# Attention scores from two float16 parts on the two halves of TensorE's rows, with the sums copied by ScalarE

### Which function is being tuned?

```python
x = x + 0.5 * ffn(layernorm(x), w_gate, w_up, w_down)
x = x + attention(layernorm(x), w_q, w_k, w_v, w_o)
x = x + 0.5 * ffn(layernorm(x), w_gate, w_up, w_down)

def attention(x, w_q, w_k, w_v, w_o):
    q, k, v = (heads(x @ w.T) for w in (w_q, w_k, w_v))   # 16 heads of 16
    q, k = apply_rope(q, cos, sin), apply_rope(k, cos, sin)
    att = softmax(einsum('bqhd,bkhd->bhqk', q, k) / sqrt(16))
    return einsum('bhqk,bkhd->bqhd', att, v).reshape(b, s, 256) @ w_o.T
```

### What does the change do?

Queries and keys are split into two float16 parts, and three products of parts (48 rows) replace six. To keep the parts in float16's range the query and key weights are scaled on the chip by powers of two, found from the norms of the weight columns; the exponential's scale, now read from a tile, takes the factor back. The 48 rows are laid out twice, on rows 0 and 64, so that a matmul of 128 columns on one half of the rows takes the place of four of 32 columns; the keys are halved between the two. On TensorE's queue a visit now holds one shifted tile on one half, two score matmuls, one on each half, and one shifted tile on the other half; half a weighing (256 of the 512 queries) follows each visit. ScalarE instead of VectorE copies the sums and the totals, the totals' turn goes through the ring of three exponential banks, the exponentials' buffer has 16 tiles instead of 8, and the division moves to GpSimd in the stage behind attention. The number of loads for queries and of stores for the shift grows from 10 to 16 a unit.

```diff
-NP = 3
-Q_RUNS = [(0, 0, 3), (3, 0, 2), (5, 0, 1)]
-K_RUNS = [(0, 0, 1), (1, 0, 1), (2, 0, 1), (3, 1, 1), (4, 1, 1), (5, 2, 1)]
-ROWS = HD * 6
+NP = 2
+Q_RUNS = [(0, 0, 2), (2, 0, 1)]
+K_RUNS = [(0, 0, 1), (1, 0, 2)]
+ROWS = HD * 3
+LANE = P // 2
+HALF_KEYS = TOK // 2
...
+                for k in range(KE):
+                    mm = pe.matmul(ps[:], ones[:], squares[:, k, :], start=(k == 0), stop=(k == KE - 1))
...
+        if scale:
+            @block.gpsimd
+            def _(g):
+                for i in range(2):
+                    w = m.w_qkv[:, :, i * E:(i + 1) * E]
+                    g.tensor_tensor(w, w, m.qk_scale[:, i:i + 1].unsqueeze(1).to_broadcast([P, KE, E]), ALU.mult)
...
-        def third(engine, c, j):
-            engine.wait_ge(s_p1, J * c + j + 1)
-            engine.tensor_tensor(parts[:, j, 2, :], rest[:, j, :], parts[:, j, 1, :],
...
+        QUADS = KT // 4
+        PAIRS = 16
+        TURN = 14
+        RING = KT + 1
...
-        probs = sb("probs", [P, 8, QB])
...
+        probs = sb("probs", [P, 16, QB])
...
+        LANE_ROWS = (0, LANE)
+        Q_LOADS = 16 * 2 * len(Q_RUNS)
+        Q_EXP_LOADS = Q_LOADS + 16 * 2 * 4
+        K_LOADS = 16 * 2 * len(K_RUNS)
...
+                for lane, base in enumerate(LANE_ROWS):
+                    for row, first, n in K_RUNS:
+                        sp.dma_start(keys[base + row * HD:base + (row + n) * HD, slot, :],
+                                     k_parts[h, first:first + n, :, lane * HALF_KEYS:(lane + 1) * HALF_KEYS]
+                                     ).then_inc(s_keys[slot], 16)
...
+                for base in LANE_ROWS:
+                    for row, first, n in Q_RUNS:
+                        sp.dma_start(buffer[base + row * HD:base + (row + n) * HD, slot, :],
+                                     q_parts[h + j // NQB, j % NQB, first:first + n, :, :]).then_inc(sems[slot], 16)
...
         @block.gpsimd
...
+                g.tensor_tensor(shift[:, 0:QT], neg[:], unit_part[:], ALU.mult).then_inc(s_scaled, 1)
+                g.wait_ge(s_scaled, 2 * u + 2)
+                g.tensor_tensor(shift[:, QT:2 * QT], scaled[:], shift[:, 0:QT], ALU.subtract).then_inc(s_parts, 1)
...
         @block.tensor
         def _(pe):
-            def score(u, n, slot, key_slot):
...
-            def shifted(u, t, slot, key_slot):
...
-            def weigh(u, g, vslot):
...
-            def finish(u, slot, reduced):
...
+            def score(p, lane, r, k):
+                i, c = p // 4, p % 4
+                row = LANE_ROWS[lane]
+                return pe.matmul(ps_max[:, p % 2, lane * 512:(lane + 1) * 512],
+                                 q_max[row:row + ROWS, r, i * P:(i + 1) * P],
+                                 keys[row:row + ROWS, k, c * 512:(c + 1) * 512],
+                                 start=True, stop=True, tile_position=(row, 0))
+            def shifted(u, t, r, k):
+                wait(pe, s_emptied, passed(u, place(t) - 2))
+                row = LANE_ROWS[t % 2]
+                pe.matmul(ps_exp[:, place(t) % 3, :], keys[row:row + ROWS + SHIFT, k, t // 2 * P:(t // 2 + 1) * P],
+                          q_exp[row:row + ROWS + SHIFT, r, :],
+                          start=True, stop=True, tile_position=(row, 0)).then_inc(s_filled, 1)
+            def visit(u, t, p, r, k, k_max):
+                shifted(u, t, r, k)
+                if k_max is not None:
+                    wait(pe, s_reduced, PAIRS * (u + 2) + p - 1)
+                    score(p, 1, r, k_max)
+                    score(p, 0, r, k_max).then_inc(s_scored, 1)
+                shifted(u, t + 1, r, k)
+            def weigh(u, q, part, vslot):
+                lo, hi = {"all": (0, QB), "left": (0, QB // 2), "right": (QB // 2, QB)}[part]
+                if part != "right":
+                    pe.wait_ge(s_emptied, passed(u, place(4 * q + 3)) + 1)
+                for i in range(4):
+                    t = 4 * q + i
+                    mm = pe.matmul(ps_sum[32 * i:32 * i + VW, lo:hi], vh[:, vslot, key_tile(t), :],
+                                   probs[:, t % 16, lo:hi], start=(q == 0),
+                                   stop=(q == QUADS - 1 and part == "right"),
+                                   tile_position=(0, 32 * i))
+                if part != "left":
+                    mm.then_inc(s_weighted, 1)
+            def finish(u, k, bank):
+                pe.wait_ge(s_sums, u + 1)
+                pe.wait_ge(s_emptied, passed(u + 1, k - 2))
                 for i in range(QT):
...
+                    for s in range(0, P, STRIP):
+                        mm = pe.matmul(ps_exp[s:s + STRIP, bank, i * (HD + 1):(i + 1) * (HD + 1)],
+                                       sums[:, i * P + s:i * P + s + STRIP], pick[:],
+                                       start=True, stop=True, tile_position=(0, s))
+                mm.then_inc(s_filled, 1)
...
+            def step(h, u, r, k, uses, k_before, k_max, key_uses):
+                first = isinstance(u, int) and u == 0
                 pe.wait_ge(s_q_exp[r], Q_EXP_LOADS * (uses + 1))
...
+                if k_max is not None:
+                    pe.wait_ge(s_q_max[r], Q_LOADS * (uses + 2))
+                    pe.wait_ge(s_keys[k_max], K_LOADS * key_uses)
+                for g in range(QUADS):
+                    visit(u, 4 * g, 2 * g, r, k, k_max)
+                    if g == 2:
+                        pe.wait_ge(s_vh, h + 1)
+                        wait(pe, s_sums, u)
+                        weigh(u, 0, "all", k)
+                    elif g > 2:
+                        weigh(u, g - 2, "right", k)
+                    elif not first:
+                        weigh(u - 1, QUADS - 2 + g, "right", k_before)
+                    if 4 * g + 2 == TURN and not first:
+                        finish(u - 1, TURN, TURN % 3)
+                    visit(u, 4 * g + 2, 2 * g + 1, r, k, k_max)
+                    if g > 1:
+                        weigh(u, g - 1, "left", k)
+                    elif g == 0 and not first:
+                        weigh(u - 1, QUADS - 1, "left", k_before)
...
+            def copy_sums(u):
+                a.wait_ge(s_weighted, QUADS * (u + 1))
+                a.copy(sums[:], ps_sum[:]).then_inc(s_sums, 1)
+            def copy_total(u, k, bank):
+                a.wait_ge(s_filled, passed(u + 1, k) + 1)
+                a.copy(m.y[:, u, :, :].rearrange("p i d -> p (i d)"),
+                       ps_exp[:, bank, 0:QT * (HD + 1)]).then_inc(s_emptied, 1)
...
             def unit(u):
+                first = isinstance(u, int) and u == 0
                 for t in range(KT):
-                    a.wait_ge(s_shifted, KT * u + t + 1)
+                    if t == TURN and not first:
+                        copy_total(u - 1, TURN, TURN % 3)
+                    a.wait_ge(s_filled, passed(u, place(t)) + 1)
                     if t % 4 == 0:
-                        wait(a, s_weighted, GROUPS * u + t // 4 - 1)
-                    a.activation(probs[:, t % 8, :], ps_exp[:, EXP_BANK[t % 4], :], ACT.Exp, scale=0.25).then_inc(s_exp, 1)
+                        wait(a, s_weighted, QUADS * u + t // 4 - 3)
+                    a.activation(probs[:, t % 16, :], ps_exp[:, place(t) % 3, :], ACT.Exp,
+                                 scale=m.exp_scale[:]).then_inc(s_emptied, 1)
+                    if t == 4 and not first:
+                        copy_sums(u - 1)
...
-            def copy_sums(u):
-                v.wait_ge(s_weighted, GROUPS * (u + 1))
-                v.wait_ge(s_turned, u + 1)
-                v.tensor_copy(sums[:], ps_sum[:]).then_inc(s_sums, 1)
-            def add_groups(u, slot):
...
-            def invert(u):
...
-            def divide(u):
...
             def negate(u, slot):
                 v.wait_ge(s_reduced, PAIRS * (u + 1))
-                wait(v, s_shift, u)
+                wait(v, s_parts, u)
                 v.tensor_reduce(neg[:], maxes[:, slot, :, :], AX.X, ALU.max, negate=True).then_inc(s_neg, 1)
-                v.tensor_reduce(shift[:, 0:QT], maxes[:, slot, :, :], AX.X, ALU.max, negate=True).then_inc(s_neg, 1)
-            def maximum(u, slot, pair, done=None):
+            def maximum(u, slot, pair):
...
-                for n in range(PAIRS):
-                    v.wait_ge(s_scored, PAIRS * u + n + 1)
-                    v.tensor_reduce(maxes[:, slot, n // 4, n % 4:n % 4 + 1], ps_max[:, max_slot(u, n, slot), :],
+                for p in range(PAIRS):
+                    v.wait_ge(s_scored, PAIRS * u + p + 1)
+                    v.tensor_reduce(maxes[:, slot, p // 4, p % 4:p % 4 + 1], ps_max[:, p % 2, :],
                                     AX.X, ALU.max).then_inc(s_reduced, 1)
-                    if n == TURN + 1 and more:
+                    if p == 1 and more:
...
-                    if n == TURN + 3 and more:
+                    if p == 5 and more:
                         transposed_shift(u - 1, 1 - slot, pair + slot - 1)
```

(191 more changed lines are left out.)

106 lines of the change are left out of this document (39 added, 67 removed).

### What did one profiled run look like?

One profiled execution on the slowest core, in us unless ns is written; L12 is line 12 of the kernel. 1 busy time (PEld: TensorE's weight loads), 2 busy tenths in 40 slices (PEclk: granted clock), 3 DMA queues, 4 the chain that ended last, 5 costly groups with the idle time before them and its releaser, 6 DMA issues. The chain is left out here.

```text
span 3672.4 us, 127510 instructions
## 1 busy us (share of the span) xinstructions
PE 3521.8 (96%) x48066; PEld 1568.3 (43%) x48066; DVE 3202.0 (87%) x4457; ACT 2427.8 (66%) x4597; POOL 464.8 (13%) x508
## 2 busy tenths in 40 slices
PE   4999979999999999999999999999999999997999
PEld 3665513333333333333333333333333333335666
DVE  7997669998999899989998998999899999984887
ACT  1222537887888788877887887788787888783222
POOL 5554610000000000000000000000000000002554
PEclk9999969999999999999999999999999999999999
DMA  2000220000000000000000010000000000000000
GB/s 87 0 0 0 103 59 12 19 9 20 9 20 11 19 9 19 10 19 11 19 10 19 10 20 10 18 11 17 19 11 20 9 19 11 11 7 1 13 16 17
DMA packets 62663, 66.50 MB, mean 18 GB/s; under 512 B 13264, under 2 KB 60112, under 8 KB 60880
## 3 DMA queue, kind: packets, MB, share of 16 engines
q1 hardware_dynamic: 62416, 62.82, 6.6%
HBM read 45.74 MB, written 16.78 MB: 17 GB/s over the span
## 5 line engine op out<-in xcount | busy, mean ns | idle before, releaser
L1045 DVE TENSOR_REDUCE at_maxes<-at_ps_max 128x1 f32<-128x1024 f32 x2048 | 2410.3, 1218 | 260.8 <-PE at_ps_max L864 244.2
L991 ACT ACTIVATE at_probs<-at_ps_exp 128x512 f32<-128x512 f32 x4096 | 2222.9, 595 | 625.0 <-PE at_ps_exp L875 526.8
L875 PE MATMUL at_ps_exp<-at_q_exp,keys 98*32 98x512 bf16 x16384 | 1251.0, 381 | 29.7 <-issue 22.5
L864 PE MATMUL at_ps_max<-keys,at_q_max 96*32 96x512 bf16 x16384 | 1124.1, 385 | 30.4 <-DMA at_q_max<-q_parts 19.1
L887 PE MATMUL at_ps_sum<-at_probs,vh 128*32 128x512 f32 x8192 | 1061.9, 594 | 1.0 <-ACT at_probs L991 1.0
L875 PEld LDWEIGHTS at_ps_exp<-at_q_exp,keys 98*32 98x32 bf16 x16384 | 424.6, 96 | 845.6 <-ACT at_probs L991 572.2
L864 PEld LDWEIGHTS at_ps_max<-keys,at_q_max 96*32 96x32 bf16 x16384 | 353.7, 96 | 645.4 <-DVE at_maxes L1045 378.8
L830 POOL TENSOR_TENSOR at_shift<-at_neg,at_shift 128x4 bf16<-128x4 f32 x128 | 25.4, 199 | 2778.2 <-DVE at_shift L1037 2778.2
L887 PEld LDWEIGHTS at_ps_sum<-at_probs,vh 128*32 128x32 f32 x8192 | 246.9, 109 | 211.2 <-ACT at_probs L991 69.7
L400 PE MATMUL ffn_ps_gu<-w_gu,ffn_x_turned 128*128 128x352 f32 x1024 | 334.3, 470 | 2.8 <-ACT ffn_x_turned L457 2.8
L467 ACT COPY ffn_h_turned<-ffn_ps_h 128x512 f32<-128x512 f32 x64 | 37.5, 585 | 362.0 <-PE ffn_ps_h L420 362.0
(11 more groups left out here) (105 smaller groups left out, 1562.1 us busy)
## 6 DMA issues: line engine op xcount, KB each, us to landing
keys<-k_parts SPq DMA_DIRECT2D x96, 128.0 KB, 4.4
at_q_exp<-at_shift_t SPq DMA_DIRECT2D x512, 0.5 KB
q_parts<-pj_parts SPq DMA_DIRECT2D x16, 384.0 KB, 2.6
k_parts<-pj_parts SPq DMA_DIRECT2D x16, 384.0 KB, 2.6
at_q_max<-q_parts SPq DMA_DIRECT2D x128, 48.0 KB
at_q_exp<-q_parts SPq DMA_DIRECT2D x128, 48.0 KB
x<-in_x SPq DMA_DIRECT2D x4, 1024.0 KB, 11.6
at_q_max<-q_parts SPq DMA_DIRECT2D x128, 32.0 KB
```

Source lines behind the costliest of these rows:

```text
L864: mm = pe.matmul(ps_max[r:r + STRIP, max_slot(u, pair, slot), (n % 2) * 512:(n % 2 + 1) * 512], q_max[0:ROWS, slot, i * P + r:i * P + r + ...
L875: mm = pe.matmul(ps_exp[r:r + STRIP, EXP_BANK[t % 4], :], keys[0:ROWS + SHIFT, key_slot, t * P + r:t * P + r + STRIP], q_exp[0:ROWS + SHIF ...
L991: a.activation(probs[:, t % 8, :], ps_exp[:, EXP_BANK[t % 4], :], ACT.Exp, scale=0.25).then_inc(s_exp, 1)
L1045: v.tensor_reduce(maxes[:, slot, n // 4, n % 4:n % 4 + 1], ps_max[:, max_slot(u, n, slot), :], AX.X, ALU.max).then_inc(s_reduced, 1)
```

### How long did it take before?

| what | value |
| --- | --- |
| time, median of 3 | 3675.12 us (3674.5 to 3683.85) |
| the profiled execution | 3674.21 us, span 3672.4 us |
| TensorE busy | 3521.8 us, 96% of the span |
| VectorE busy | 3202.0 us, 87% |
| ScalarE busy | 2427.8 us, 66% |
| GpSimd busy | 464.8 us, 13% |
| mean granted clock of TensorE | 0.984 |

### What was predicted before the run?

The prediction took VectorE to bound attention at about 19.2 us a unit, ScalarE close behind. From 3675 us it took 245 saved in attention and added 10 outside: 3440 us, range 3375 to 3575.

### Did it help?

The kernel now needs 6.7% less time.

The changed kernel takes 3430.96 us (median of 4, 3429.5 to 3434.09) against 3677.57 us for the kernel before on the same chip (median of 4, 3674.5 to 3683.85): a ratio of 0.9329, 95% interval 0.9312 to 0.9345. The profiled execution has a span of 3427.7 us, 244.7 us less than before.

What follows compares the result with a forecast made beforehand.

Steps and rivals of the forecast that it cites:

- The other stages: Outside attention: the bound on the weights, their scaling and the division on GpSimd add some 10 us, by a guess.
- That step: In attention, VectorE becomes the limit at about 19.2 us a unit, ScalarE close behind with 17.4 us of exponentials.
- TensorE's need: In attention, about 14.5 us a unit: scores and shifted scores fall from 13.9 to about 7 us, weighing stays 6.9.
- The third taken off for coupling: In attention, a third off the at most 365 us, for coupled engines, head changes and ends; about 245 us left.
- The saving: In attention, a unit at 19.2 instead of 22.1 us; 126 units save 365 us at most.
- The way to a slower kernel: In attention, TensorE 75% busy holds the clock at 1.2 GHz: 28 us a unit, about 4450 us; slower had 0.07.
- The other rival: In attention, row halves don't overlap: TensorE needs about 21.5 us a unit, time near 3650 us; no separate chance given.
- The copy of the sums on ScalarE: In attention, ScalarE gets two copies, of sums and totals, estimated under 1 us a unit; VectorE loses them.

### Why the forecast of the time was right and its reasons only in part

**The forecast.** It named 3440 us, and 3431 us was measured, a gain of 6.7%. Attention was to give 245 us, and from the first reduction to the last exponential it gave 244. The other stages were to cost some 10 us, a guess, and cost none that can be seen: that is most of the 9 us between the two.

**Main cause: the two halves of the rows overlap, and TensorE stops being the limit.** Before the change TensorE spent 20.7 of a unit's 21.9 us on matmuls, by the distances between their starts. (A unit is the attention work of one head and 512 queries.) With the scores on two halves, a shifted tile and a score matmul start at the same time (both at 1715.48 us in the trace), and a visit of four matmuls and half a weighing takes 1.11 us. With both halves contracted in one product, so that the same number of matmuls in the same order can't overlap, it took 1.54 us and the kernel 4123 us, 12% slower than before the change. So the rest of the change without the overlap would have lost time; the overlap of the halves is what pays. The Trainium skill, "TensorE: Matmul & The Clock Gate", section "Part 3: Packing small matmuls — row/col tiling", says that matmuls on distinct row groups run concurrently, with starts some 4 ns apart; the trace agrees, with starts less than 0.01 us apart.

**Where the gain stops: ScalarE, not VectorE.** The forecast made VectorE the new limit at 19.2 us a unit, with ScalarE close behind at 17.4 us of exponentials and under 1 us of copies. That step failed. The unit takes 19.95 us, and ScalarE is the busiest engine, 97% from 600 to 2800 us against VectorE's 93%. The step had taken the exponential's cost from the kernel before (0.54 us of busy time each), but the change also reads the scale from a tile instead of a constant, and exponentials then start 0.58 to 0.59 us apart. With the scale written as a constant and nothing else changed, they started 0.49 us apart and the kernel took 3345.5 us, 85 us less. With VectorE's reductions made 128 ns shorter each, the time stayed at 3426 us and VectorE waited instead. The diff showed the tile as an operand; counted as a cost, 32 x 0.59 = 18.9 us and two copies of 0.8 us make 19.7 us, above VectorE's 19.2, and would have named the right engine. The Trainium skill, "ScalarE: Activation LUTs", section "What ACT_TABLE_LOAD costs", says that each pointer operand adds about 93 ns to an activation; the trace agrees, with 0.09 to 0.10 us between the intervals.

**TensorE's need was undersized.** The forecast gave it 14.5 us a unit. A visit of 1.11 us makes 17.8 us for 16 visits, and the turn of the sums comes on top (0.46 us, the duration of those matmuls in the trace): about 18.2 us, an estimate. Half a weighing was taken as half of 0.86 us, but it takes 0.57 to 0.58 us, and another 0.30 us pass between the start of the last of a visit's four matmuls and that of the weighing, where 0.21 had been counted. So all three engines stand within about 10% of the unit's 19.95 us, and no single one has much to give back: with ScalarE relieved, a unit came down by 0.65 us to 19.30 us.

**The third taken off for coupling was near, by luck.** The forecast took a third off the gain because engines of nearly equal load wait for each other; that stood for 0.95 us a unit over VectorE's 19.2, so 20.15 us, and 19.95 was measured. But VectorE was busy 2055 of 2200 us, which is 18.6 us a unit, and not 19.2: the waits come to 1.3 us. Of these, 0.65 us went with the constant scale. The 0.9 us that were left then (a unit of 19.30 us, VectorE busy 2100 of 2200 us, 18.4 us) may be the coupling that was meant; no run takes them apart. The scale's cost, which the forecast didn't have, was met by a VectorE that needed less than it said. The saving was also counted from 22.1 us a unit, the value of one window, where the mean of the stage is 21.90.

**The way to a slower kernel.** A granted clock of 0.50 was given as the strongest danger, from a stretch of the kernel before in which TensorE was 72% busy and the mean clock 0.69. That mean mixes two levels: read in pieces, the clock was 1.00 up to 460 us, 0.50 from 480 to 520 us, after TensorE had been busy only 4.4 of 20 us, and 1.00 again from 540 us on. The danger didn't come: in the changed kernel the clock is 0.98 to 1.00 from 540 to 3000 us, with TensorE busy 95% of the time. It did come in a kernel that differs only in the rows used: with all score matmuls on rows 0 to 63 the clock stayed at 0.50 all through attention and the kernel took 6664 us. The other rival, halves that don't overlap, was priced at 21.5 us a unit and 3650 us (its own terms, 126 times 0.6 us less a third, and the 10 us, give nearer 3635). Measured with both halves in one product it is 25.4 us a unit and 4123 us: half a weighing took 0.57 instead of 0.43 us there too, and a visit's four matmuls 0.97 instead of 0.87.

**The copy of the sums on ScalarE.** The forecast counted it as under 1 us with the copy of the totals, and the two take 0.59 and 0.22 us. With that copy alone put back on VectorE, behind its fourth reduction, the kernel took 3499 us, 68 us more, although ScalarE is the limit. At that place the next weighing has to wait for the copy: TensorE stood 0.8 us a unit for it, and the unit grew by 0.5 us. So the place alone may account for the loss; how the copy would do at another place in VectorE's order wasn't tried.

### What carries over to other kernels?

When a change lifts one engine out of the way, price every operand that it alters on the engines next in line: a scale read from a tile instead of a constant cost 85 us here, a quarter of what the whole change with a constant scale gains over the kernel before (331 us). A constant can only replace it where its value is known when the kernel is built. Take the cost of a piece of a group of matmuls from a trace in which it runs as a piece; half of a weighing's start-to-start distance (0.43 us) missed 0.15 us in each of 16 visits.

### What did the hardware show that was not expected?

With every score and shifted matmul on rows 0 to 63, TensorE was busy 100% of the time from 600 to 700 us and the granted clock was 0.50, there and to the end of attention; on 112 rows, just as serial, it was 0.99 to 1.00 from 540 us on. In both runs the clock was 0.50 from 480 to 520 us, after TensorE had waited 18 us for the first loads of queries; in the one it rose, in the other it stayed. Why it stayed there is left open.

An exponential of 128x512 whose scale lies in a tile started 0.58 to 0.59 us after the one before it, against 0.49 us with a constant. Its mean duration says less: 734 ns where exponentials run back to back, and 687 ns with all matmuls on rows 0 to 63, where ScalarE mostly waits between them, against 595 to 599 ns with a constant.
